# A third landing slot for the adjacency pieces of a graph-attention layer, and the chunk programs written out

## What was changed

The landing tile of the adjacency pieces has three buffers in place of two; piece 4c + q of chunk c goes into buffer (4c + q) modulo 3, and three pieces in place of two are issued before the first chunk. To make room, one of the two row tiles (s1bc0) moves into the unused end of Xt. Since the buffer of a piece now repeats after three chunks, the hardware loops of VectorE, ScalarE and SyncE over chunks are replaced by 16 written-out chunks, whose semaphore waits are on constants. Pool's program was written out before as well; the order of its issues and normalisations stays, and so do the two buffers of the transposed piece.

```diff
+NATS = 3
...
-        nat = [r.take(fp8, CH // SQ, JP0 * SQ) for _ in range(S0)]
+        nat = [r.take(fp8, CH // SQ, JP0 * SQ) for _ in range(NATS)]
...
-        s1bc0 = [r.take(f32, H0, CH) for _ in range(2)]
+        spare0 = Region(NB * H0 * PARTS * K0, NB * XW // 2, Xt[:, :].bitcast(f32))
+        s1bc0 = [spare0.take(f32, H0, CH), r.take(f32, H0, CH)]
...
         def load0(c, q):
 
-            s = q % S0
+            s = (c * NP0 + q) % NATS
...
-        def pair_loops0(eng, chunk):
-
-            with eng.Fori(0, NCH // 2 - 1) as pair:
-                chunk(pair * 2, pair, 0, (pair * 2 + 1, pair, 1))
-                chunk(pair * 2 + 1, pair, 1, (pair * 2 + 2, pair + 1, 0))
-            chunk(NCH - 2, NCH // 2 - 1, 0, (NCH - 1, NCH // 2 - 1, 1))
-            chunk(NCH - 1, NCH // 2 - 1, 1, None)
+        def each_chunk0(chunk):
+
+            for c in range(NCH):
+                chunk(c, c % 2, (c + 1, 1 - c % 2) if c < NCH - 1 else None)
...
         def transpose0(c, k):
 
-            s = k // QP % S0
-            first = isinstance(c, int) and c == 0 and k < QP * S0
+            s, piece = k // QP % S0, c * NP0 + k // QP
+            n = piece % NATS
             if k % QP == 0:
-                wait_alone(dve, nat_in[s], at(c, 16 * PG * NP0 // S0, 16 * PG * (k // QP // S0 + 1)))
-                if not first:
-                    wait_alone(dve, adj_stored[s], at(c, 16 * NP0 // S0, 16 * (k // QP // S0)))
-            if not first:
+                wait_alone(dve, nat_in[n], 16 * PG * (piece // NATS + 1))
+                if piece >= S0:
+                    wait_alone(dve, adj_stored[s], 16 * (piece // S0))
+            if piece >= S0:
                 wait_alone(dve, plus_ready0, at(c, NG0, k + 1 - QP * S0))
...
-            with sync.Fori(0, NCH) as c:
+            for c in range(NCH):
                 for q in range(NP0):
                     store(c, q)
...
-        EARLY0 = min(S0, NB * P // (IB * JP0 * P // 4))
+        EARLY0 = NATS
...
             def load(c, q, first):
-                s = q % S0
-                if not (first and q < S0):
-                    wait_alone(pool, transposed, at(c, NG0, (q - S0 + 1) * QP))
+                piece = c * NP0 + q
+                if piece >= NATS:
+                    wait_alone(pool, transposed, (piece - NATS + 1) * QP)
                 load0(c, q)
```

More of the change, by code:

```diff
@@ L649, in gat_kernel @@
         s1row0 = s1_rows[0].rearrange("h (c n) -> c h n", n=CH)
-        nat_in = [sem(f"nat_in{s}") for s in range(S0)]
+        nat_in = [sem(f"nat_in{s}") for s in range(NATS)]
         transposed = sem("transposed")
@@ L720, in main0_act, with chunk @@
                 side0(0, k, 0)
-            def chunk(c, pair, slot, following):
+            def chunk(c, slot, following):
                 for k in range(AHEAD0, NG0):
@@ L729, in chunk @@
                 if following:
-                    wait_alone(act, s1bc_in[1 - slot], at(following[1], 16, 16))
+                    wait_alone(act, s1bc_in[1 - slot], at(following[0] // 2, 16, 16))
                     for k in range(AHEAD0):
@@ L733, in chunk @@
                 copy_out0(c, 0)
-            pair_loops0(act, chunk)
+            each_chunk0(chunk)
         def compare0(c, k, slot):
@@ L753, in transpose0 @@
         def transpose0(c, k):
-            s = k // QP % S0
-            first = isinstance(c, int) and c == 0 and k < QP * S0
+            s, piece = k // QP % S0, c * NP0 + k // QP
+            n = piece % NATS
             if k % QP == 0:
-                wait_alone(dve, nat_in[s], at(c, 16 * PG * NP0 // S0, 16 * PG * (k // QP // S0 + 1)))
-                if not first:
-                    wait_alone(dve, adj_stored[s], at(c, 16 * NP0 // S0, 16 * (k // QP // S0)))
-            if not first:
+                wait_alone(dve, nat_in[n], 16 * PG * (piece // NATS + 1))
+                if piece >= S0:
+                    wait_alone(dve, adj_stored[s], 16 * (piece // S0))
+            if piece >= S0:
                 wait_alone(dve, plus_ready0, at(c, NG0, k + 1 - QP * S0))
-            m = nat[s].rearrange("p m j -> p (m j)").bitcast(bf16).rearrange("p (g i c s) -> p c g i s", g=PG, i=IB, s=SQ)
+            m = nat[n].rearrange("p m j -> p (m j)").bitcast(bf16).rearrange("p (g i c s) -> p c g i s", g=PG, i=IB, s=SQ)
             for j in range(GJ0 // PAIR):
@@ L795, in group @@
                 elif following:
-                    wait_alone(dve, s1bc_in[1 - slot], at(following[1], 16, 16))
+                    wait_alone(dve, s1bc_in[1 - slot], at(following[0] // 2, 16, 16))
                     compare0(following[0], 0, 1 - slot)
```

## The computation

```python
h = jnp.maximum(_layernorm(x, axis=-1), 0.0)
x = x + _L0_gnn_ref(h, adj, ...)
h = jnp.maximum(_layernorm(x, axis=-1), 0.0)
x = x + _L1_gnn_ref(h, adj, ...)
...
# layer 0
e = jax.nn.leaky_relu(s1[:, None, :] + s2[None, :, :], ALPHA)
e = jnp.where(adj[:, :, None] == 1, e, NEG)
att = jax.nn.softmax(e, axis=1)
h_prime = jnp.einsum('ijh,jhc->ihc', att, W3h)
```

## The kernel as it stood

| | before |
|---|---|
| median of 3 runs | 4205.6 us |
| lowest, highest | 4203.91, 4527.81 us |
| profiled execution | 4196.85 us |
| its span | 4195.2 us |
| TensorE matmul, busy share of the span | 90% |
| VectorE | 89% |
| ScalarE | 86% |
| Pool | 20% |
| layer 0's first and last matmul (line 838) | at 158.5 and 1630.7 us |

### Profiler output for the unedited kernel

One profiled execution on the slowest core, in us unless ns is written; L12 is line 12 of the kernel. 1 busy time (PEld: TensorE's weight loads), 2 busy tenths in 40 slices (PEclk: granted clock), 3 DMA queues, 4 the chain that ended last, 5 costly groups with the idle time before them and its releaser, 6 DMA issues.

```text
span 4195.2 us, 128665 instructions
## 1 busy us (share of the span) xinstructions
PE 3788.8 (90%) x53730; PEld 3354.2 (80%) x53730; DVE 3739.3 (89%) x3767; ACT 3599.8 (86%) x3361; POOL 840.6 (20%) x1042
## 2 busy tenths in 40 slices
PE   4599999999999996389999999999899999999994
PEld 2599999999999995268888778888778887788883
DVE  7876777777677767989999999999999999999998
ACT  4777787777777774599999999999999999999994
POOL 3155455555545554000000000000000000000000
PEclk8799999999999998699999999999999999999997
DMA  2778878878887883167777777777777777777776
GB/s 45 87 92 107 104 103 102 110 105 101 107 103 104 100 105 101 58 222 242 253 250 247 242 240 258 246 257 246 229 251 250 255 249 242 238 248 254 249 244 219
DMA packets 454807, 762.03 MB, mean 182 GB/s; under 512 B 18444, under 2 KB 170894, under 8 KB 441934
## 3 DMA queue, kind: packets, MB, share of 16 engines
q1 hardware_dynamic: 306764, 664.32, 47.8%
q0 software_dynamic: 139232, 78.40, 23.9%
q10 hardware_dynamic: 8226, 10.95, 1.1%
HBM read 871.76 MB, written 83.17 MB: 228 GB/s over the span
## 4 chain that ended last, share of the span: by engine, by line
PE 37%; ACT 17%; DVE 14%; issue 13%; POOL 11%; DMA 8%; SPq 1%; DVEq 0%; POOLq 0%; ACTq 0%
ACT work L975 16%; PE bank L1144 15%; PE bank L838 13%; PE bank L1137 7%; DMA work<-in_adj 6%; DVE work L1006 3%; DVE work L993 2%; POOL work L676 2%; POOL rec L908 1%; POOL w L899 1%; DVE work L444 1%; POOL work L897 1%; POOL work L898 1%; DVE Xt L463 1%; DVE work L459 1%
## 5 line engine op out<-in xcount | busy, mean ns | idle before, releaser
L975 ACT ACTIVATE work<-work,s_all 128x2048 int8<-128x2048 f32 x1216 | 2305.3, 2022 | 35.8 <-PE bank L1144 30.1
L1144 PEld LDWEIGHTS bank<-Xt,work 128*128 128x128 fp8e4 x32768 | 1532.4, 97 | 193.1 <-issue 125.6
L1144 PE MATMUL bank<-Xt,work 128*128 128x102 bf16 x32768 | 1570.4, 208 | 80.3 <-DVE work L1006 77.8
L838 PE MATMUL bank<-Xt,work 128*128 128x195 bf16 x16384 | 1434.1, 248 | 84.8 <-DVE work L780 70.1
L838 PEld LDWEIGHTS bank<-Xt,work 128*128 128x128 fp8e4 x16384 | 1412.2, 98 | 106.6 <-issue 104.6
L687 ACT ACTIVATE work<-work,s_all 128x512 int8<-128x512 f32 x1792 | 1121.9, 715 | 230.2 <-PE bank L838 224.0
L1006 DVE TENSOR_TENSOR work<-work 128x2048 int32<-128x2048 int32 x512 | 1187.6, 2319 | 9.2 <-ACT work L975 8.9
L993 DVE TENSOR_SCALAR work<-work,s_all 128x2048 fp8e4<-128x2048 f32 x832 | 1057.9, 1319 | 5.7 <-DMA work<-s_rows 4.9
L1137 PE MATMUL bank<-Xt,work 128*128 128x408 bf16 x4096 | 831.3, 344 | 50.2 <-PEq L1121 36.4
L1137 PEld LDWEIGHTS bank<-Xt,work 128*128 128x128 fp8e4 x4096 | 367.8, 96 | 317.1 <-issue 55.5
L766 DVE STREAM_TRANSPOSE work<-work 128x512 bf16<-128x512 bf16 x512 | 331.6, 685 | 282.5 <-DMA work<-in_adj 282.1
(11 more groups left out here) (109 smaller groups left out, 1326.7 us busy)
## 6 DMA issues: line engine op xcount, KB each, us to landing
work<-adjT SPq DMA_DIRECT2D x512, 1024.0 KB, 5.4
work<-in_adj POOLq DMA_DIRECT2D x256, 256.0 KB, 13.4
adjT<-work SPq DMA_DIRECT2D x64, 1024.0 KB, 5.3
work<-s_rows SPq DMA_DIRECT2D x32, 1024.0 KB, 8.3
work<-s_rows ACTq DMA_DIRECT2D x16, 512.0 KB, 4.8
work<-x_dram SPq DMA_DIRECT2D x16, 512.0 KB, 6.8
x_in<-in_x POOLq DMA_DIRECT2D x64, 64.0 KB, 21.5
h_dram<-work SPq DMA_DIRECT2D x8, 512.0 KB, 2.6
```

Of the source, the lines that this page charges most:

```text
L838: last = nc.tensor.matmul(bank[n][:, t * PARTS * K0:(t + 1) * PARTS * K0], m[k % SLOTS][:, h, j // PAIR, i * P:(i + 1) * P, j % PAIR], X0[ ...
L975: last = nc.scalar.activation(mask8[k % SLOTS][:, :, j // PAIR, :, j % PAIR].bitcast(i8), s1, ACT.Sign, bias=s2_all[:, k * GJ1 + j, h:h + 1])
L1144: last = nc.tensor.matmul(acc[:, n * M1:(n + 1) * M1], mask8[k % SLOTS][:, i % WIDE, j // PAIR, i // WIDE * P:(i // WIDE + 1) * P, j % PAI ...
```

## On the chip

Run time stayed within half a per cent, up by 0.17%.

| | before | after |
|---|---|---|
| median of 20 runs | 4203.7 us | 4209.8 us |
| ratio, 95% interval | 1 | 1.0017 [1.0011, 1.0023] |
| span of the profiled execution | 4195.2 us | 4207.2 us |
| layer 0's first matmul starts | 158.5 us | 169.1 us |
| from there to its last matmul's start | 1472.2 us | 1471.5 us |

The change made the kernel slower by a sixth of a per cent: 6.1 us by the medians, 7 us by the ratio. The two profiles, single executions, say where: of the 12.0 us between their spans 10.6 us lie ahead of layer 0's first matmul, -0.7 us in layer 0, and 2.1 us behind it, in code that the change doesn't touch. So the start alone lost more than the whole kernel; what gave some 4 us back the profiles don't show.

The account below looks back on a forecast made before the run. The prediction took layer 0's chunk loop over Pool's issue order, about 92 us a chunk and untouched by the change, as the bound. With -8 us for constants and +3 us for the third early piece it expected 4200 us, 4165 to 4225.

Parts of the forecast that it names:

- the loop: Layer 0, about 92 us per chunk: Pool issues the next chunk's first piece only behind its fourth normalisation; the change leaves this order.
- constants in place of registers and branches: VectorE's link of layer 0's loop: shorter by some 0.5 us a chunk, an estimate, -8 us in all.
- the third early piece: Before layer 0: it shares the DMA engines with the 4.62 us row load the first mask waits for, perhaps +3 us.
- Pool's 59.6 us of waiting for transpositions: Pool in layer 0, 13 waits, about 4.6 us a chunk, before the chunk's second piece: goes, but isn't on the loop.
- VectorE's waiting for pieces: VectorE in layer 0: most of its 257.4 us of waiting for adjacency pieces should stay.
- a perfect feed: TensorE in layer 0, 89.5 us a chunk: gains at most 2.7 us for each of 15 chunks, 41 us or 1%.
- second sign: TensorE's wait for VectorE's masks, only 21.0 us in 1,200 us, given as support that faster feeding pays little.
- the fetching of longer programs: ACT's and VectorE's programs, fetched while DMA engines are busy: 2 us a chunk on the loop, 30 us, 4236 us.

## Review

### Why the prediction was right about the loop and wrong about the start

The main cause of the measured +0.17%: Pool issues a third adjacency piece before the first phase ends, the preparation that all engines must have finished before layer 0 starts. An engine reports the phase's end with a drain, and Pool's drain goes on until about 1 us after the traffic of all its early pieces has died out: 37.6 us with three pieces against 26.9 us with two. So Pool, not VectorE, ends the phase; the load of the row values that the first mask needs goes out behind it, at 156.3 us in place of 146.0 us, and layer 0's first matmul starts at 169.1 us in place of 158.5 us. With two early pieces and all else of the change left in, the kernel took 0.9992 of the time before, 10.5 us less than the changed kernel's 1.0017.

The forecast of 4200 us amounts to 4205.6 us less 8 us for constants in place of registers and branches, plus 3 us for the third early piece. Both terms failed, and so the kernel came out slower where it was forecast a little faster.

- The prediction counted the third early piece as traffic beside the row load, perhaps +3 us. This is the main step that failed. The sharing is real and was sized rightly: with Pool's drain moved ahead of the issues, the row load took 8.61 us in place of 4.62 us, the first matmul came 3.7 us later than before, and the kernel took 1.0004 of the time before. But in the changed kernel the row load isn't slowed, at 4.95 us; it is issued 10.3 us late, because it stands behind the phase's end and the drain. The term was worth 10.6 us in place of 3 us, and by another path than the prediction had it; with 10.6 us the sum would have been 4208.2 us, on the slower side. The profile before held the warning: Pool's drain of 26.9 us ended at 142.5 us, only 2.6 us before VectorE's began.
- It credited constants in place of registers and branches with -8 us, 0.5 us a chunk, worked out from no row. Not found: with the written-out programs and two slots the kernel took 0.9994 [0.9985, 1.0003] of the time before. That is -2.5 us, between -6.3 and +1.3 us, which holds zero and not -8. Without this credit, and with the 3 us left as they were, the sum would have been 4208.6 us, close to the 4209.8 us measured, but by luck: the 3 us stood for another path than the one that cost the time.
- It said that the third slot doesn't touch the chunk's loop. Right: layer 0 took 1471.5 us after 1472.2 us. Pool's 59.6 us of waiting for transpositions (300 to 1500 us) went, as said, and turned into 63.3 us more of waiting for bank copies. VectorE's waiting for pieces went down by 19.5 us of 257.4 us, and TensorE got hardly any of it: its wait for masks went from 21.0 to 15.7 us.
- It had the loop run over Pool, where the next chunk's first piece is issued behind the fourth normalisation. Right in kind, too narrow in the piece. In the changed kernel's profile the chain of waits goes over the chunk's third piece, behind the first normalisation; with three slots and two early pieces it went over the next chunk's first piece again. Both are late by Pool's order. Issuing the third piece ahead of the first normalisation and the next chunk's first ahead of the last took layer 0 from 1462.8 to 1422.5 us and the kernel to 0.9875 of the time before; with two slots and the same order it was 0.9885. So the gain that a third slot was to bring lay in the order, and the number of slots is hardly a part of it.
- It put the most that a perfect feed could pay at 41 us or 1%. Too low by some 11 us: the new order of Pool's issues, with three slots, took 1.25% off, some 52 us, and layer 0 was 49.7 us shorter than before. The bound was made from 89.5 us a chunk; undisturbed chunks take 88.8 us, and 15 x (92.2 - 88.8) = 51 us. Its second sign, TensorE's 21.0 us of waiting for masks, was only a part of TensorE's idle time, 35.3 us from 300 to 1500 us.
- It named the fetching of longer programs, +30 us, as the strongest way to be slower. Not seen: with the programs written out and two early pieces the kernel took 0.9992 of the time before with three slots and 0.9994 with two.

What stays open: whether Pool's drain waits for the landing itself or for its own last work on those DMAs, since both end together; and whether the third slot, or the written-out programs, are worth a few us in the steady stage, which would fit the changed kernel's 6 to 7 us after a start that was 10.6 us later.

### What to carry to other kernels

A prefetch that is issued before a phase's end can delay that end: look up the drains and their ends in the trace, and how far the slowest of the other engines is behind them. Before adding a buffer, see what stands ahead of the issue in the issuing engine's program; a free slot did next to nothing here for loads that were queued behind other work. A wait that the change removes has to be followed to where the engine waits next: here 59.6 us of Pool's waiting became 63.3 us of another wait.

### What was not expected of the hardware

A drain on Pool with nothing but DMA issues ahead of it since its last computation took 26.5 to 37.6 us, about as long as the pieces were in flight; put ahead of the issues, with no piece in flight yet, it took 0.041 us; the drains of ScalarE and VectorE at the same place took 1.5 us or less.

In one place a short stall of TensorE cost more than its idle time. In the changed kernel TensorE had a gap of 2.17 us ahead of 758.04 us, waiting for masks. Three stretches around it (columns: us, busy us and matmuls, weight loads, VectorE, ScalarE, Pool, granted clock, DMA share, GB/s):

```profile
754.00:760.00 6.00, 3.83 (x38) 3.50 (x36) 6.00 (x8) 4.89 (x9) 4.90 (x7) 0.88 1.14 77
760.00:766.00 6.00, 6.00 (x61) 5.83 (x59) 6.00 (x8) 0.94 (x2) 5.21 (x6) 0.83 0.93 70
766.00:772.00 6.00, 6.00 (x73) 6.00 (x71) 6.00 (x8) 4.89 (x9) 4.96 (x6) 1.00 0.43 175
```

A full stretch holds 73 matmuls; the first two held 38 and 61, 47 short, which is 47 x 6.0 / 73 = 3.9 us for a gap of 2.17 us. The granted clock was 0.88 and 0.83 there, so for a part of them at the lower level, 1.2 GHz, and 1.00, 2.4 GHz, again behind them. What it fell short of 1.00 is 6.0 x 0.12 + 6.0 x 0.17 = 1.7 us, just what was lost beyond the gap. Not every gap brought this: one of 2.08 us ahead of 851.68 us, in the same trace, left the granted clock at 1.00.

```profile
844.00:850.00 6.00, 5.60 (x66) 5.37 (x63) 2.82 (x4) 4.67 (x8) 4.86 (x7) 1.00 1.17 101
850.00:856.00 6.00, 4.32 (x51) 4.35 (x52) 6.00 (x7) 4.13 (x7) 5.25 (x6) 1.00 1.17 87
856.00:862.00 6.00, 6.00 (x73) 6.00 (x70) 6.00 (x8) 4.40 (x7) 4.84 (x6) 1.00 0.24 21
```

Such drops can be only a small part of the 40 to 50 us by which the new order of Pool's issues shortened layer 0. The same columns from 300 to 1500 us, before and then with the new order and three slots:

```profile
300.00:1500.00 1200.00, 1164.71 (x13299) 1145.25 (x13297) 900.40 (x1092) 930.84 (x1507) 656.52 (x847) 0.99 0.82 104
```

```profile
300.00:1500.00 1200.00, 1197.26 (x13829) 1187.02 (x13827) 961.99 (x1133) 963.38 (x1565) 666.32 (x867) 1.00 0.84 108
```

The new order runs 530 matmuls more, at 1200 / 13829 us each some 46 us. TensorE's idle time fell from 1200 - 1164.71 = 35.3 us to 2.7 us, which is 32.6 us of them; the waits for masks were only 21.0 us of it before. What the granted clock fell short of 1.00, summed over stretches of 12 us, was 6.7 us before and nothing with the new order.
